# Two count products for a unit of edges instead of three, with the first tile's keys over all 20 columns

**Profile.** How to read it: one execution, slowest core, us unless ns; L and a number is a source line. 1 busy time by engine, 2 the same in 40 slices (tenths; PEclk the granted TensorE clock), 3 DMA queues, 4 the chain that set the end, 5 groups by cost and what they waited for, 6 DMA issues and landing times.

```text
span 756.1 us, 13302 instructions
## 1 busy us (share of the span) xinstructions
PE 582.0 (77%) x3971; PEld 482.6 (64%) x3971; DVE 495.7 (66%) x1866; ACT 296.2 (39%) x672; POOL 412.4 (55%) x434
## 2 busy tenths in 40 slices
PE   4478577598778768677597688697697959999994
PEld 2247577585677646666466577576586657978764
DVE  7587666775686767877667777767764335526456
ACT  9524344453556443545344544444520000000074
POOL 6556676666666666666656566656657666000000
PEclk9957655668766788769889599999788976999998
DMA  4312444454445544645527366555556363282003
GB/s 118 95 43 74 147 122 147 133 156 146 141 147 166 165 154 134 195 126 172 195 86 228 114 211 194 197 172 183 177 183 207 126 205 117 77 297 83 2 1 86
DMA packets 97035, 108.21 MB, mean 143 GB/s; under 512 B 10805, under 2 KB 81446, under 8 KB 96962
## 3 DMA queue, kind: packets, MB, share of 16 engines
q1 hardware_dynamic: 80898, 79.25, 33.4%
q0 software_dynamic: 13312, 27.29, 12.4%
q10 hardware_dynamic: 2752, 0.79, 0.5%
HBM read 81.73 MB, written 25.56 MB: 142 GB/s over the span
## 4 chain that ended last, share of the span: by engine, by line
PE 44%; DVE 28%; issue 11%; another core or an unknown queue 7%; ACT 4%; DVEq 4%; DMA 1%; SPq 0%; ACTq 0%
PE psum L1056 11%; PE psum L1002 9%; PE psum L1008 7%; PE psum L1032 6%; DVE etype_hot L1391 6%; PE psum L1023 6%; DVE sums_flat L1512 4%; DVE etype_hot L1388 4%; DVE adj_flat L1482 3%; DVE weighted L1310 2%; ACT adj_flat L807 2%; ACT adj_flat L781 1%; PE psum L1186 1%; DMA adjacency<-adj_flat 1%
## 5 line engine op out<-in xcount | busy, mean ns | idle before, releaser
L717 POOL DMA_INDIRECT gathered_flat<-in_x_dram,src_i x416 | 410.2, 986 | 229.8 <-issue 93.5
L1002 PE MATMUL psum<-weighted,gathered_flat 128*128 128x160 f32 (+1 forms) x832 | 178.1, 345 | 12.8 <-issue 9.2
L1512 DVE TENSOR_TENSOR sums_flat<-psum,sums_flat 128x180 f32 x208 | 71.9, 346 | 166.2 <-PE psum L1008 65.5
L1002 PEld LDWEIGHTS psum<-weighted,gathered_flat 128*128 128x128 f32 x832 | 158.3, 241 | 30.2 <-issue 27.6
L1023 PE MATMUL psum<-etype_hot 128*128 128x300 f16 (+2 forms) x624 | 117.7, 311 | 71.1 <-issue 36.4
L1008 PEld LDWEIGHTS psum<-hot,attrs 128*128 128x128 f32 x832 | 138.3, 234 | 8.5 <-issue 8.5
L781 ACT ACTIVATE adj_flat<-zero_col 128x450 f16<-128x450 f32 x208 | 108.3, 577 | 84.4 <-DMA adjacency<-adj_flat 61.6
L1008 PE MATMUL psum<-hot,attrs 128*128 128x20 f32 (+1 forms) x832 | 132.4, 274 | 7.6 <-issue 7.4
L1391 DVE TENSOR_SCALAR etype_hot<-iota_key,key_t 128x300 f16<-128x300 f16 (+1 forms) x416 | 134.5, 326 | 0.0
L1023 PEld LDWEIGHTS psum<-etype_hot 128*128 128x128 f16 x624 | 69.6, 133 | 90.3 <-issue 58.3
L805 ACT ACTIVATE gathered_flat<-psum 128x25 f16<-128x25 f32 x182 | 34.7, 191 | 197.1 <-remote 91.8
(11 more groups left out here) (144 smaller groups left out, 348.0 us busy)
## 6 DMA issues: line engine op xcount, KB each, us to landing
attrs<-in_edge_attr_dram SPq DMA_DIRECT2D x51, 512.0 KB
adjacency<-adj_flat SPq DMA_DIRECT2D x26, 900.0 KB
sums_flat<-adjacency SPq DMA_DIRECT2D x13, 576.0 KB
gathered_flat<-in_x_dram,src_i POOLq DMA_INDIRECT x416
coef<-adjacency SPq DMA_DIRECT2D x23, 288.0 KB
sums_flat<-adjacency SPq DMA_DIRECT2D x5, 648.0 KB, 8.6
sums_flat<-adjacency SPq DMA_DIRECT2D x9, 288.0 KB
out_dram<-gathered_flat SPq DMA_DIRECT2D x6, 256.0 KB
```

The lines of the kernel that those rows point to most:

```text
L717: pool.indirect_dma_start(gathered[:, t % (RING * GROUP), :], None, x[:, :], bass.IndirectOffsetOnAxis(src_i[:, t:t + 1], 0)).then_inc(gat ...
L1002: nc.tensor.matmul(ps[:, 0:B, STARTS[i]:STARTS[i] + WIDTHS[i]], gathered[:, (u * UNIT + i) % (RING * GROUP), 0:F], weighted_tiles(s, i)[:, ...
L1512: nc.vector.tensor_tensor(window, unit_psum(u), window, ALU.add).then_inc(added, 1)
```

**Starting point.**

| | before |
|---|---|
| median of 3 runs | 754.34 us (754.3 to 757.18) |
| profiled execution, its own time | 757.9 us |
| its span | 756.1 us |
| mean granted clock of TensorE | 0.812 |
| TensorE busy | 582.0 us (77%), 3971 products |
| TensorE weight loads | 482.6 us (64%) |
| VectorE busy | 495.7 us (66%) |
| ScalarE busy | 296.2 us (39%) |
| GpSimd busy | 412.4 us (55%) |

**Reference program.**

```python
# layer 0: relational, 8 bases, 32 relations
msg = sum_b (x[src] @ weight[b]) * w_comp[etype][:, b]
x1  = layernorm(x + relu(segment_sum(msg * norm, dst) + bias0))
# layer 1
neigh = segment_sum(x1[src] + edge_attr, dst)
rst   = (1 + eps) * x1 + neigh
h     = relu(batchnorm(rst @ W1 + b1) * gamma + beta)
out   = layernorm(x1 + h @ W2 + b2)
```

**Patch.** The first tile's keys are built over all 20 columns of the window (25 x 20 = 500 values instead of 25 x 12 = 300). The first product then covers the whole window and opens the accumulation for all of it, and the second tile's 375 columns are added in one product instead of two of 175 and 200. The key ring is laid out anew: each of its 6 places holds 500 and 375 (+1) values, and the buffer grows from 26 x 128 to 27 x 128 columns.

```diff
-    PITCH = HIGHS * BACK + 1
+    PITCH = HIGHS * WIN
...
-        WIDTHS, STARTS, KEY_WIDTHS = (WIN, BACK), (0, SHIFT), (FRONT, BACK)
+        WIDTHS, STARTS, KEY_WIDTHS = (WIN, BACK), (0, SHIFT), (WIN, BACK)
...
-        key_hot = etype_hot_flat[:, 0:KEYRING * UNIT * PITCH // 2].bitcast(F16).rearrange("p (s t n) -> p s t n", t=UNIT, n=PITCH)
+        KEY_PLACE = PITCH + HIGHS * BACK + 1
+        LOW_AT = KEYRING * KEY_PLACE // 2
+
+        def key_tile(u, i):
+            lo = u % KEYRING * KEY_PLACE + i * PITCH
+            return etype_hot_flat[:, 0:LOW_AT].bitcast(F16)[:, lo:lo + HIGHS * KEY_WIDTHS[i]]
...
                     for i in range(UNIT):
-                        source = key_hot[:, u % KEYRING, i, 0:HIGHS * KEY_WIDTHS[i]].rearrange("p (h n) -> p h n", h=HIGHS)
-                        for lo, hi in ((0, FRONT), (FRONT, WIN)):
-                            if STARTS[i] < hi and lo < STARTS[i] + KEY_WIDTHS[i]:
-                                lo = max(lo, STARTS[i])
-                                last = nc.tensor.matmul(adj_counts(u)[:, :, lo:hi], low_hot[:, u % KEYRING, i, :],
-                                                        source[:, :, lo - STARTS[i]:hi - STARTS[i]],
-                                                        start=(i == 0), stop=(i == UNIT - 1 and hi == WIN))
+                        lo, n = STARTS[i], KEY_WIDTHS[i]
+                        last = nc.tensor.matmul(adj_counts(u)[:, :, lo:lo + n], low_hot[:, u % KEYRING, i, :],
+                                                key_tile(u, i).rearrange("p (h n) -> p h n", h=HIGHS),
+                                                start=(i == 0), stop=(i == UNIT - 1))
                     last.then_inc(counts_mm, 1)
...
                     n = HIGHS * KEY_WIDTHS[i]
-                    last = nc.vector.tensor_scalar(key_hot[:, u % KEYRING, i, 0:n], iota_key[:, 0:n],
-                                                   key_t[:, t:t + 1], None, ALU.is_equal)
+                    last = nc.vector.tensor_scalar(key_tile(u, i), iota_key[:, 0:n], key_t[:, t:t + 1], None, ALU.is_equal)
```

More of the change, by code:

```diff
@@ L17 @@
 WIN = 20
-FRONT = 12
 SHIFT = 5
@@ L80, in gnn_resnorm_kernel @@
     BLOCKS = PAIRS // BLOCK
-    PITCH = HIGHS * BACK + 1
-    assert SHIFT <= FRONT <= BACK and PITCH % 2 == 0
+    PITCH = HIGHS * WIN
+    assert SHIFT <= BACK and PITCH % 2 == 0
     assert PAIR * GROUP * P <= 2048 and KEYS <= 512 and FAR > KEYS and BLOCKS % 2 == 1
@@ L225, in gnn_resnorm_kernel @@
         assert U <= 2 * P and 10 * P + sum(ranges) <= T * B
-        etype_hot_flat = sb("etype_hot", [P, 26 * P])
-        assert 26 * P >= N and 52 * P >= KEYRING * UNIT * PITCH
+        etype_hot_flat = sb("etype_hot", [P, 27 * P])
+        assert 27 * P >= N
         relation_col = sb("relation_col", [P, 1])
@@ L258, in gnn_resnorm_kernel @@
         gathered = gathered_flat[:, 0:RING * GROUP * F].rearrange("p (t f) -> p t f", f=F)
-        LOW_AT = KEYRING * UNIT * PITCH // 2
-        assert LOW_AT + KEYRING * UNIT * P // 2 <= 26 * P
+        assert LOW_AT + KEYRING * UNIT * P // 2 <= 27 * P
         low_hot = etype_hot_flat[:, LOW_AT:LOW_AT + KEYRING * UNIT * P // 2].bitcast(F16) \
```

**Effect.** Change in run time: +0.65%.

| | before | after |
|---|---|---|
| median | 755.29 us (32 runs, 749.77 to 761.52) | 761.36 us (32 runs, 753.06 to 767.73) |
| ratio | | 1.0065, 95% interval 1.0045 to 1.0085 |
| profiled execution, its own time; span | 757.9; 756.1 us | 757.36; 755.6 us |
| TensorE busy, products | 582.0 us, 3971 | 572.7 us, 3763 |
| VectorE busy | 495.7 us | 508.7 us |

The kernel became slower by 0.65%, 4.9 us at 755.29. The medians of all runs lie 6.1 us apart; the ratio compares only the runs in the faster of the two states that both kernels show, and the text goes by it. Runs of one kernel spread over more than 10 us, so the two profiled executions, whose spans are alike, say nothing of the time; they show what the engines do.

What follows compares the result with a forecast made beforehand. No single engine was taken to bound the kernel from about 150 to 560 us; waits pass between TensorE, VectorE and partly ScalarE. TensorE 8 plus VectorE 5 made 13 us, less 5, giving 762 us, 8 times in 10 between 752 and 773.

Steps and rivals of the forecast that it cites:

- The two engines' terms: Added work on the path from about 150 to 560 us: TensorE 8 us and VectorE 5 us, sum 13 us.
- deduction of 5 us: Taken off the 13 us: added work partly fills waits, and fewer instructions may shorten 36.4 us of idle ending in issue.
- VectorE, forecast 5 us: Key comparisons: 200 more values cost 69 ns, 14 us over 208 units; 0.34 of it on the path, 5 us.
- the share from the chain: Chain of waits gives key comparisons 45 us of 134.5 us busy, about 0.34 on the path; count products 0.39.
- TensorE, forecast 8 us: Count products: 200 more columns less one product's fixed part, 0.10 us a unit, 21 us; 0.39 on the path, 8 us.
- The first reason: For the deduction: work added to two engines that wait for each other partly fills waits; not sized separately.
- The other side, 751 us: Count products: 12 us of issue time returns, longer high clock gives 4 us; faster by over 0.5% had chance 0.14.

**Why the prediction was right, and where its terms were off.**

The main cause of the loss is the longer key comparison on VectorE: with the first tile's keys over 500 values and TensorE's three products as before, the kernel took 1.0043 of the time before (interval 1.0009 to 1.0078), and with the wide products and the short keys 1.0000 (0.9971 to 1.0029). The change as a whole has 1.0065 (1.0045 to 1.0085), 4.9 us.

- **The time and its direction held, in part by luck.** Forecast were 762 us, between 752 and 773, as 754.3 plus about 8; measured were 761.36 us, but against 755.29 in as many runs, and by the ratio the loss is 4.9 us. The size of the loss was overrated by more than half; part of the close match of the times is the median of before, which rose by 1 us with more runs. The two engines' terms came to 13 us where the runs show about 5, and a deduction of 5 us, one of whose two reasons failed, made up for more than half of that.
- **VectorE, forecast 5 us: right in kind, somewhat large.** The forecast took 69 ns a unit from mean durations (341 - 315 ns for 75 values), 14 us, and put 0.34 of it on the path, the share of the key comparisons' busy time that the chain of waits names. By the distance of starts the turn grows from 0.21 to 0.26 us, 11 us in all. Measured were 3.2 us, 0.3 of it. A short operation that nobody waits for, 0.07 us a unit or 15 us, cost 5.4 us, 0.36 of it. Both agree with the share from the chain, but their intervals allow anything from 0.06 to 0.5.
- **TensorE, forecast 8 us: mis-sized, the step that was off most.** The forecast took 0.10 us a unit at the mean clock, 21 us, and put 0.39 of it on the path. The wide products alone cost 0 (at most 0.29%, 2.2 us); 600 added columns cost 0.67%, 5.1 us, so the change's part comes to 1.3 to 1.7 us. Two things were missed. First, a unit's period at a granted clock of 1.0 grew by 0.06 us, from 1.19 to 1.25, and not by 0.08: 200 columns are worth 85 ns and the product that goes gives 27 back. Second, and larger, the clock isn't fixed. The mean granted clock over the runs was 0.824 with 675 columns and the short keys, 0.844 with 875 and 0.877 with 1275; it was 0.822 with the long keys and 675 columns, so it goes with TensorE's columns. At the higher clock TensorE's other work shortens: with 600 columns more the count products' busy time rose by 37.2 us between 150 and 550 us, and that of the whole engine by 12.4 us. So the added columns bought back much of their own time. How much of the rest filled waits was not separated.
- **The deduction of 5 us: the sum needed it, one of its reasons fell.** It supposed that added work partly fills waits, and that fewer instructions shorten the time TensorE loses to issue. With two products instead of three and no column more the ratio was 0.9996 (0.9965 to 1.0026), and with the change's wide products split into three again it was 1.0047 against the change's 1.0065: no gain from fewer products is seen. The idle time ahead of the count products stayed at 71 us. The first reason was not tested by itself; the shares of 0.34 and 0.39 leave out work beside the path already. What is shown to have lowered TensorE's price is the clock, and the sum held it fixed at 0.84.
- **The other side, 751 us, where 12 us of issue time come back and a higher clock gives 4 us more.** The issue part didn't come: a ratio near 0.985 is excluded by the kernel with two products and no column more, whose interval starts at 0.9965. The clock did rise, but through the added columns and not through fewer instructions, with which alone it stayed at 0.824; and no time below that of the kernel before came of it, as the wide products alone show (1.0000).

The parts add up: 0.43% for the keys and 0.17 to 0.22% for the columns make 0.60 to 0.65%, and 0.65% was measured; by the intervals each part is known to about 0.3%, so the fit is closer than it could be relied on to be.

The rival that the long comparisons cost time through the gathers on GpSimd has a true first step: between 150 and 550 us a gather lasts 1002 to 1006 ns in the three kernels with long keys and 986 to 995 ns in the five with short ones. The Trainium skill, "SBUF — State Buffer", section "Terms", says that VectorE and GpSimd share a pair of ports which one instruction holds to its end while the other engine blocks; the direction of these durations agrees. But the short operation cost at least about as much for its turn as the long keys, at 991 ns a gather, so the loss doesn't need the gathers. The comparisons of the low part, whose work is the same everywhere, point to a second way in which the long keys cost VectorE time: their mean was 249 ns before, 254 with the wide products alone, 266 with the long keys alone and 269 in the change, while the median stayed at 246 or 247 ns, so a few of them became much longer. Why is not shown. How much of the keys' 3.2 us goes through gathers or such waits was not separated.

**What to carry to other kernels.**

When two engines wait for each other and work is added to both, price each from its own added turn. VectorE's, times its share in the chain of waits, was most of the loss here (0.3 to 0.36 of it, with wide intervals). Read that turn, on every engine, from the distance of starts over a whole period, not from the durations. On TensorE ask what clock the stretch is granted: here, at a mean of 0.82, more columns in the same gaps raised it, and the engine's other products got part of the time back; fewer instructions for the same columns gave nothing that the runs could resolve.

**What the runs showed of the hardware that was not expected.**

- TensorE's mean granted clock rose with how much it streams even at an unchanged number of products: 0.823 with three products of 675 columns, 0.877 with three of 1275; with two products of 675 columns it was 0.824. TensorE has two levels, 1.2 and 2.4 GHz, so these means give an estimate of the part of the time it spent at the upper one: (0.877 - 0.5) / 0.5 = 75% against 65%. The Trainium skill, "TensorE: Matmul & The Clock Gate", section "What's actually happening", says that the throttled state is the default and that activity releases it; these means agree.
- A product has a price of its own beside its columns: at a granted clock of 1.0 a unit's period was 27 ns shorter with two products than with three, both at 675 columns (1.162 and 1.189 us) and at 875 (1.247 and 1.274 us).
- An operation on 3 values costs 0.07 us of VectorE's turn, more than 200 added values in a comparison that already runs (0.05 us).
